# One copy moved from GpSimd to ScalarE, five matmul passes reordered, one small operation of the end moved to ScalarE

### What is the reference?

```python
# x: 4096 x 128, adj: 4096 x 4096 of zeros and ones (diagonal one), W: 128 x 128, b: one number
y = jnp.linalg.norm(x, axis=-1, keepdims=True)
A = x @ x.T / (y @ y.T)
A = jnp.tanh(A * b / 8.0) * 8.0
A = jnp.exp(A) * adj
A = A / jnp.sum(A, axis=-1, keepdims=True)
r = x + (A @ x) @ W.T + bias
out = (r - mean(r)) / sqrt(var(r) + 1e-5)      # over the last axis
```

### Which lines change?

Three things. For the nine queued units ScalarE, not GpSimd, copies the second half of the straight tile into DH, one step later, after the exp of the first half of the next unit; GpSimd then waits for it before the subtraction. In the five steps whose unit two before is on the diagonal, so that there is no accX pass between the transposes, the low pass into accD comes right after the high pass and ahead of the last two transposes. The variance of the first five row blocks is scaled and epsilon added by ScalarE at the end of step 34 instead of by VectorE at the start of step 35.

```diff
--- before.py
+++ after.py
@@ -136,7 +136,8 @@
         s_E = sem("s_E")
         s_mD = sem("s_mD")
         s_mX = sem("s_mX")
-        s_HD = sem("s_HD")
+        s_HDP = sem("s_HDP")
+        s_HDA = sem("s_HDA")
         s_LD = sem("s_LD")
         s_PT = sem("s_PT")
         s_HX = sem("s_HX")
@@ -165,6 +166,7 @@
         s_rstdC = sem("s_rstdC")
         s_oC = sem("s_oC")
         s_early = sem("s_early")
+        s_spread = sem("s_spread")
         s_oP = sem("s_oP")
 
         block = ctx.enter_context(nc.Block())
@@ -183,6 +185,9 @@
             t.pair = k < a
             t.split = a >= 2 and (a, k) != places[-1]
             t.d = sum(o.split for o in units)
+            t.highA = g in QUEUED
+            t.dA = sum(o.highA for o in units)
+            t.dP = 2 * t.d - t.dA
             t.q = sum(o.pair for o in units)
             t.queued = g in QUEUED
             t.m = sum(o.queued for o in units)
@@ -403,11 +408,15 @@
                     part = slice(2 * h, 2 * h + 2)
                     if t.queued and h == 1:
                         low_queued(t, 1)
-                    pool.wait_ge(s_mD, 2 * t.g + h + 1)
-                    nc.gpsimd.tensor_copy(DH[t.d % 2][:, part, :], M[slot(t.tileD)][:, part, :]).then_inc(s_HD, 1)
+                    if h == 0 or not t.highA:
+                        pool.wait_ge(s_mD, 2 * t.g + h + 1)
+                        nc.gpsimd.tensor_copy(DH[t.d % 2][:, part, :], M[slot(t.tileD)][:, part, :]).then_inc(s_HDP, 1)
                     if t.queued and h == 0:
                         low_queued(t, 0)
-                    pool.wait_ge(s_HD, 2 * t.d + h + 1)
+                    if h == 1 and t.highA:
+                        pool.wait_ge(s_HDA, t.dA + 1)
+                    else:
+                        pool.wait_ge(s_HDP, t.dP + h + 1)
                     nc.gpsimd.tensor_tensor(DL[t.d % 2][:, part, :], M[slot(t.tileD)][:, part, :],
                                             DH[t.d % 2][:, part, :], ALU.subtract).then_inc(s_LD, 1)
 
@@ -435,7 +444,7 @@
                         nc.gpsimd.tensor_tensor(part, part, bc(xmean, J, D), ALU.subtract).then_inc(s_xc, 1)
             for n in range(NB - 1):
                 if n < LATE:
-                    pool.wait_ge(s_early, 12)
+                    pool.wait_ge(s_early, 11)
                 else:
                     pool.wait_ge(s_rstd, n - LATE + 1)
                 rows = block_of(ORDER[n])
@@ -518,6 +527,13 @@
                 act.wait_ge(s_mX, 2 * t.q + h + 1)
                 nc.scalar.activation(XSH[:, part, :], M[slot(t.tileX)][:, part, :], ACT.Copy).then_inc(s_XSH, 1)
 
+            def high_D(t):
+                part = slice(2, C)
+                if t.d >= 2:
+                    act.wait_ge(s_aggD, t.g - 1)
+                act.wait_ge(s_mD, 2 * t.g + 2)
+                nc.scalar.activation(DH[t.d % 2][:, part, :], M[slot(t.tileD)][:, part, :], ACT.Copy).then_inc(s_HDA, 1)
+
             def mean(J):
                 act.wait_ge(s_xb, J + 1)
                 for m in range(C * J, C * J + C):
@@ -543,10 +559,11 @@
             for g in range(UNITS):
                 t, p1 = units[g], unit(g - 1)
                 for h in range(2):
-                    if g not in FINISH:
+                    if g not in FINISH or h == 0:
                         exponentials(t, h)
-                    elif h == 0:
-                        exponentials(t, 0)
+                    if h == 0 and p1 is not None and p1.queued:
+                        high_D(p1)
+                    if g in FINISH and h == 0:
                         exponentials(t, 1)
                     if t.queued and h == 1:
                         high_queued(t, 0)
@@ -577,6 +594,11 @@
                     mean(MEAN.index(g))
                 if g in FINISH and FINISH[g] < LATE:
                     variance(FINISH[g])
+                if g == UNITS - 2:
+                    done = slice(0, C * LATE)
+                    act.wait_ge(s_ssy, LATE)
+                    nc.scalar.activation(std[:, done], var[:, done], ACT.Identity, scale=1.0 / D, bias=epsc[:, :]) \
+                        .then_inc(s_spread, 1)
             def variance_of_chunk(c):
                 m = C * LASTBLOCK + c
                 act.wait_ge(s_yC, c + 1)
@@ -780,21 +802,19 @@
             def rstd_of_first_blocks():
                 done = slice(0, C * LATE)
                 i32 = mybir.dt.int32
-                dve.wait_ge(s_ssy, LATE)
-                nc.vector.tensor_scalar(std[:, done], var[:, done], 1.0 / D, EPS, ALU.mult, ALU.add).then_inc(s_early, 1)
-                dve.wait_ge(s_early, 1)
+                dve.wait_ge(s_spread, 1)
                 nc.vector.tensor_scalar(bits[:, done], std[:, done].bitcast(i32), 1, None, ALU.logical_shift_right) \
                     .then_inc(s_early, 1)
-                dve.wait_ge(s_early, 2)
+                dve.wait_ge(s_early, 1)
                 nc.vector.tensor_scalar(near[:, done].bitcast(i32), bits[:, done], -1.0, 1597463007.0, ALU.mult, ALU.add) \
                     .then_inc(s_early, 1)
                 for n in range(3):
-                    dve.wait_ge(s_early, 3 * n + 3)
+                    dve.wait_ge(s_early, 3 * n + 2)
                     nc.vector.scalar_tensor_tensor(step[:, done], near[:, done], -0.5, std[:, done], ALU.mult, ALU.mult) \
                         .then_inc(s_early, 1)
+                    dve.wait_ge(s_early, 3 * n + 3)
+                    nc.vector.tensor_tensor(step[:, done], step[:, done], near[:, done], ALU.mult).then_inc(s_early, 1)
                     dve.wait_ge(s_early, 3 * n + 4)
-                    nc.vector.tensor_tensor(step[:, done], step[:, done], near[:, done], ALU.mult).then_inc(s_early, 1)
-                    dve.wait_ge(s_early, 3 * n + 5)
                     nc.vector.scalar_tensor_tensor((near, near, rstd)[n][:, done], step[:, done], 1.5, near[:, done],
                                                    ALU.add, ALU.mult).then_inc(s_early, 1)
 
@@ -947,8 +967,10 @@
                     pe.wait_ge(s_acc, previous_close(t).addD + 1)
                 for c in range(C):
                     m = C * t.k + c
-                    if c % 2 == 0:
-                        pe.wait_ge(s_HD, 2 * t.d + c // 2 + 1)
+                    if c == 2 and t.highA:
+                        pe.wait_ge(s_HDA, t.dA + 1)
+                    elif c % 2 == 0:
+                        pe.wait_ge(s_HDP, t.dP + c // 2 + 1)
                     nc.tensor.matmul(accD[:, :], vH[:, m, :], DH[t.d % 2][:, c, :], start=t.opens and c == 0,
                                      stop=False)
                     nc.tensor.matmul(accD[:, :], vL[:, m, :], DH[t.d % 2][:, c, :], start=False, stop=False)
@@ -1065,6 +1087,9 @@
                     high_D(p1)
                 elif p1 is not None and g > 1:
                     whole_D(p1)
+                alone = p1 is not None and p1.split and p2 is not None and not p2.pair
+                if alone:
+                    low_D(p1)
                 if p2 is not None and p2.pair and not soon:
                     high_X(p2)
                 if p1 is not None and p1.turned and g not in FINISH:
@@ -1075,7 +1100,7 @@
                     turned(p1, 1)
                 if p2 is not None and p2.pair and not soon:
                     low_X(p2)
-                if p1 is not None and p1.split:
+                if p1 is not None and p1.split and not alone:
                     low_D(p1)
                 if p1 is not None and p1.turned and g in FINISH:
                     turned(p1, 2)
```

### Where does the old version spend its time?

How to read it: one execution, slowest core, us unless ns; L and a number is a source line. 1 busy time by engine, 2 the same in 40 slices (tenths; PEclk the granted TensorE clock), 3 DMA queues, 4 the chain that set the end, 5 groups by cost and what they waited for, 6 DMA issues and landing times.

```text
span 346.0 us, 4911 instructions
## 1 busy us (share of the span) xinstructions
PE 323.3 (93%) x1700; PEld 176.6 (51%) x1700; DVE 256.1 (74%) x385; ACT 243.2 (70%) x413; POOL 280.1 (81%) x207
## 2 busy tenths in 40 slices
PE   5689989989998999998899998999999999999985
PEld 5445545545454554554455454545545455464545
DVE  4998977678657876578588388868777768686795
ACT  5757777657865886679568658866949469586674
POOL 2921279568999899999998999999899979879772
PEclk9999999999999999999999999999999999999999
DMA  7999859616398639919793896679878997823024
GB/s 208 417 396 422 327 221 355 231 52 243 74 332 353 244 63 313 425 52 304 230 387 112 199 378 243 251 160 361 311 148 331 256 333 238 289 48 75 1 103 142
DMA packets 51000, 83.29 MB, mean 241 GB/s; under 512 B 39072, under 2 KB 39840, under 8 KB 42784
## 3 DMA queue, kind: packets, MB, share of 16 engines
q1 hardware_dynamic: 50832, 82.91, 70.2%
q10 hardware_dynamic: 144, 0.07, 0.1%
HBM read 71.43 MB, written 2.10 MB: 213 GB/s over the span
## 4 chain that ended last, share of the span: by engine, by line
PE 44%; POOL 25%; ACT 15%; DVE 10%; issue 6%; POOLq 0%; DVEq 0%; ACTq 0%
PE S L903 14%; POOL DL L411 11%; POOL XSL L396 11%; ACT S L502 5%; PE accD L960 5%; PE TZ L927 5%; DVE M L742 3%; PE accX L979 3%; PE accX L978 3%; ACT XH L511 3%; ACT S L504 3%; PE accD L954 3%; PE accD L952 3%; ACT XSH L519 3%; POOL DH L407 3%
## 5 line engine op out<-in xcount | busy, mean ns | idle before, releaser
L411 POOL TENSOR_TENSOR DL<-M,DH 128x1024 f16<-128x1024 f32 x64 | 136.5, 2132 | 4.4
L502 ACT ACTIVATE S<-S,scale 128x1024 f32<-128x1024 f32 x72 | 78.6, 1092 | 71.9 <-PE S L903 71.9
L733 DVE SCALAR_TENSOR_TENSOR M<-S,M 128x1024 f32<-128x1024 f32 x56 | 68.2, 1218 | 52.6 <-ACT S L504 52.5
L742 DVE SCALAR_TENSOR_TENSOR M<-S,M 128x1024 f32<-128x1024 f32 x72 | 87.3, 1214 | 12.1 <-ACT S L504 11.9
L407 POOL CAST DH<-M 128x1024 f16<-128x1024 f32 x64 | 66.4, 1038 | 30.7 <-DVE M L742 30.3
L504 ACT ACTIVATE S<-S 128x1024 f32<-128x1024 f32 x72 | 72.6, 1008 | 2.4
L903 PE MATMUL S<-xhi 128*128 128x512 f16 x144 | 54.6, 379 | 4.0 <-DVE M L742 2.5
L903 PE MATMUL S<-xlo,xhi 128*128 128x512 f16 x144 | 54.6, 379 | 0.0
L903 PE MATMUL S<-xhi,xlo 128*128 128x512 f16 x144 | 54.6, 379 | 0.0
L511 ACT ACTIVATE XH<-TZ 128x512 f16<-128x512 f32 x76 | 41.6, 596 | 16.1 <-PE TZ L927 16.1
L748 DVE TENSOR_TENSOR XL<-TZ,XH 128x512 f16<-128x512 f32 x76 | 48.6, 680 | 3.4 <-ACT XH L511 3.2
(11 more groups left out here) (127 smaller groups left out, 344.2 us busy)
## 6 DMA issues: line engine op xcount, KB each, us to landing
M<-in_adj SPq DMA_DIRECT2D x64, 1024.0 KB, 7.1
xrow<-in_x SPq DMA_DIRECT2D x8, 256.0 KB, 5.2
xT<-in_xt SPq DMA_DIRECT2D x8, 256.0 KB, 6.9
out<-xrow SPq DMA_DIRECT2D x7, 256.0 KB, 2.2
out<-xrow SPq DMA_DIRECT2D x3, 64.0 KB, 1.5
XH<-XSH SPq DMA_TRANSPOSE x9, 4.3
XL<-XSL SPq DMA_TRANSPOSE x9, 4.3
wrow<-in_wt SPq DMA_DIRECT2D x1, 64.0 KB, 3.1
```

The source lines that it names most:

```text
L411: nc.gpsimd.tensor_tensor(DL[t.d % 2][:, part, :], M[slot(t.tileD)][:, part, :], DH[t.d % 2][:, part, :], ALU.subtract).then_inc(s_LD, 1)
L502: nc.scalar.activation(half, half, ACT.Tanh, scale=scale[:, :]).then_inc(s_tanh, 1)
L733: nc.vector.scalar_tensor_tensor(tile, S[:, part, :], PSCALE, tile, ALU.mult, ALU.mult) \
L742: nc.vector.scalar_tensor_tensor(tile, S[:, part, :], PSCALE, tile, ALU.mult, ALU.mult) \
```

### How long did it take before?

| what | value |
|---|---|
| time, median of 3 runs | 348.13 us (347.73 to 348.17) |
| profiled execution: its own time, and its span | 347.9 us, 346.0 us |
| PE, POOL busy | 323.3 us (93%), 280.1 us (81%) |
| DVE, ACT busy | 256.1 us (74%), 243.2 us (70%) |
| granted clock of TensorE | 1.0 |
| GpSimd copy DH, mean (64 of them) | 1.038 us |
| GpSimd subtraction DL, mean (64 of them) | 2.132 us |
| ScalarE copy XSH at 265.12 us (128 x 1024, fp32 to fp16) | 1.05 us |
| four low matmuls into accD in the chain of waits | 0.86 us |
| step after the queued unit at 265 us: exp of half 0 | 270.70 to 271.71 us |
| tanh of half 1, exp of half 1 there | from 271.62, from 272.73 us |
| masks X and D of half 1 there | from 274.01, from 275.14 us (1.21 us each) |
| first cosine matmul of half 1 of the next unit there | 277.54 us |

### Did it help?

Change in run time: -1.7%.

The kernel after took 342.0 us (341.91 to 342.12, 4 runs), the kernel before, measured beside it, 348.14 us (347.73 to 348.17, 4 runs). The ratio is 0.983, with a 95% interval from 0.9818 to 0.9842: 1.7% faster, about 6 us. The forecast was 345.3 us, so half of the gain was missed, and the time lies under the range (343.8 to 347.4 us). The profiled execution has a span of 340.1 us, against 346.0 us.

A forecast was written before the change was run, and what follows sets the result against it. The prediction took TensorE to bound the kernel, so only its waits could be won: 2.0 us from the low passes, 0.4 from the copies and 0.5 at the end, 2.9 us off 348.1, giving 345.3 us (343.8 to 347.4).

The forecast's parts named there:

- What bounds the kernel: Whole kernel: TensorE bounds it, busy 323.3 of 346.0 us; the change can bring only its few waits.
- The moved low passes: Five steps whose unit two before is diagonal: low matmuls fill TensorE's transpose wait, 0.4 us each, 2.0 us.
- The copies: Nine queued units: 0.4 us stall covered, later masks cancel it after seven; 0.8 us kept, 0.4 us lost, net 0.4 us.
- The mechanism that the forecast named: Next unit's second half: ScalarE's copy makes tanh and exp 1 us later, so the last two masks too.
- The FINISH steps: Two last queued units, in the finishing steps: about 0.2 us lost each.
- The end: VectorE's 1.42 us operation: 0.2 us gained if the next inherits its wait, up to 1.2 us if not; 0.5 us taken.
- The sum: Whole kernel: 2.0 + 0.4 + 0.5 = 2.9 us off 348.1 us, predicted 345.3 us.
- The strongest way to the other side: After seven units ScalarE's copy delays last masks further, 0.5 us each, unabsorbed: 348.9 us; slower by over 0.2%: chance 0.08.

The follow-up runs named there:

- the four experiments: Kernel before with copies alone 343.93 us, passes alone 346.23 us; kernel after with copy behind both halves 355.57 us, one more ScalarE operation behind each copy 345.11 us.

### Why was the prediction right in direction and wrong in size?

The forecast was 345.3 us; it became 342.0 us. The main cause of the gain is that the last GpSimd subtraction of a queued unit (the low part DL of the straight tile) no longer holds TensorE up. In the kernel before it ended after TensorE wanted it, nine times, since GpSimd had to make the copy DH in front of it; in the kernel after one such wait is left. ScalarE now makes that copy, and the subtraction starts up to 0.87 us sooner. With the nine copies alone the kernel took 343.93 us beside 347.96 us: 4.0 of the 6 us.

- **What bounds the kernel.** Said: TensorE, busy 323.3 of 346.0 us, so only its waits can be won. Right: its busy time stayed (323.6 us) and the span fell by 5.9 us.
- **The moved low passes.** Said: the 0.86 us of matmuls fit into the 1.31 us wait for VectorE's XL, but the next cosines' second half is then held by the last mask, so 0.4 us in each of five steps, 2.0 us. Right: 0.39 us per step in the trace, 1.95 us. What the forecast left out is that in the step after queued unit 16 TensorE then meets GpSimd sooner and loses 0.39 us again. With the passes alone moved the kernel took 346.23 us, 1.7 us off, and TensorE's wait for DH there grew by 0.39 us; in the kernel after, that step gained 0.70 us instead of the 1.09 us that it gained with the copies alone.
- **The copies: the step that failed.** Said: the copy gives 0.4 us back each time, but delays the last masks of the next unit by about 1.15 us (from 276.35 to 277.5 us), as much as the room before TensorE wants them, so nothing is gained after seven of nine units, and in total 0.4 us. Measured: 3.6 us in the kernel after (4.0 us with the copies alone). The mask delay was mis-sized. In the kernel before the last mask started 4.44 us after the exp of the first half (275.14 - 270.70), in the kernel after 5.16 us (271.04 - 265.88): 0.72 us later. TensorE, with its wait of 0.39 us gone (0.23 us in the profile's bracket, which leaves out 0.16 us by which matmuls are shown to overlap), wanted the mask 0.80 us later than it used to be ready (277.54 - 0.39 - 276.35). So it came 0.08 us in time, where the forecast had it 0.35 us late.
- **Why the masks moved by 0.72 and not by 1.15 us.** The forecast had tanh and exp 1 us later and the masks 1.15 us. ScalarE's tanh moved by 0.95 us, as one copy occupies its queue for that long (266.80 to 267.75) and not for its 1.05 us. The Trainium skill ("ScalarE: Activation LUTs", "What ACT_TABLE_LOAD costs") states 186 ns plus 0.833 ns per element for an operation with immediate scale and bias, and that back-to-back ones overlap by about 93 ns; that makes an estimate of 0.95 us, and the trace agrees. The other 0.23 us were in VectorE's queue: in the kernel before its mask X of the second half began at 274.01 us, 0.27 us after the exp had ended at 273.74. The forecast passed ScalarE's delay on to the masks in full, as if this gap were a latency from ScalarE to VectorE. It was the tail of VectorE's mask before it (272.88 + 1.22 = 274.10 us), that is, room: in the kernel after the mask begins 0.03 us after the exp (269.87 to 269.90).
- **How little room was left** is shown by a further ScalarE operation of 128 x 512 elements behind each copy, which takes 0.52 us of its queue: the kernel then took 345.11 us, and six of the nine steps lost 0.5 us each. Half of the gain hangs on half a microsecond in the right place. The mechanism that the forecast named was there, and its size was not.
- **The FINISH steps.** Said: 0.2 us lost in each of two. Measured: 0.26 and 0.24 us gained, in part by the same error. The masks do hold TensorE there, for 0.43 us from start to start (0.27 us in the bracket), but the wait for DL that they replace had cost 0.68 us (0.52 us in the bracket), not the 0.4 us of the other steps.
- **One step left out.** After queued unit 16 TensorE waited in the kernel before for GpSimd's DH as well as for DL (0.20 and 0.74 us), as GpSimd was behind: its copy DH ran only from 165.00 to 166.04 us, while TensorE had begun the high pass at 164.87. With the copies alone that step gave 1.09 us, not 0.4.
- **The end.** Said: 0.2 us if the wait of VectorE's long operation passes on to the next, up to 1.2 us if not, 0.5 us taken. Measured: 0.2 us; the wait passed on. From the start of the last unit's second half of cosines to the end took 18.54 to 18.55 us in all three kernels that left the operation on VectorE and 18.33 to 18.34 us in all three that moved it.
- **The sum.** The terms 2.0, 0.4 and 0.5 us taken off 348.1 us make 345.2 us, where the forecast says 345.3; seven times 0.5 us on top of that is 348.8 us, where it says 348.9. Neither changes the range.
- **The strongest way to the other side**, a ScalarE that delays the masks by more than reckoned, did not occur; the ScalarE operation added behind each copy shows what it would have been worth, 0.5 us per step in six steps.

A general shortage of GpSimd does not explain the result: with the same nine copies on ScalarE, but behind both halves of the next unit, the kernel took 355.57 us, slower than before the change, and TensorE waited for the copy and again for the subtraction behind it.

### What carries over to other kernels?

When one operation in a chain moves to another engine, what pays is how much sooner the last operation of the chain can start, and what it costs is read from the room of the work behind it in the new engine's queue; busy shares (here 81% of GpSimd and 70% of ScalarE in the kernel before) tell neither. Measure that room from the end of each operation to the start of its consumer, and ask whether the consumer's engine was still busy in between: if so, the gap is room, not latency. When terms of a few tenths cancel in a step that recurs nine times, give the term its own uncertainty times nine; the two sides here, 0.4 us gained or none, were worth 3 us.

### What did the runs show of the hardware?

A short tensor_scalar of VectorE (128 x 20) that began while GpSimd was subtracting lasted until just after GpSimd's end. In the kernel before it was the one on the variance, 1.42 us from 328.36 us to 329.78, while the subtraction on GpSimd ended at 329.74. In the kernel after that operation is gone, and the next one, on integers, takes its place in the wait. The subtraction of the kernel before, then the rows of the kernel after:

```profile
327.61 2.13 POOL L411 TENSOR_TENSOR DL<-M,DH 128x1024 f16<-128x1024 f32 x1
...
322.85 1.24 DVE L806 TENSOR_SCALAR bits<-std 128x20 int32<-128x20 int32 x1
324.12 0.18 DVE L809 TENSOR_SCALAR near<-bits 128x20 int32<-128x20 int32 x1
...
321.93 2.13 POOL L420 TENSOR_TENSOR DL<-M,DH 128x1024 f16<-128x1024 f32 x1
```

It ends at 324.09 us, the subtraction at 324.06. The same operation took 0.18 us in the kernel before, when GpSimd was idle. Near the end of the kernel before, the same is seen in a row of four equal operations: four tensor_scalar of 128 x 128 took 0.28, 0.56, 0.29 and 0.29 us, and the second is the only one that began while GpSimd was at work.

```profile
341.67 0.56 DVE L856 TENSOR_SCALAR xrow<-xrow,rstd 128x128 f32<-128x128 f32 x1
...
341.11 1.04 POOL L442 TENSOR_TENSOR xrow<-xrow,rstd 128x512 f32<-128x512 f32 x1 [2.88 <-DVE rstd L803]
```

GpSimd's operation ends at 342.15 us. The Trainium skill ("SBUF — State Buffer", "Who interferes with whom") states that a tensor_scalar of VectorE can take the port pair that it shares with GpSimd, and that whichever comes second is blocked until the first has finished; both traces agree with it, and so do those of the four experiments, where the same operations last 1.24 or 1.42 us and 0.56 us. No run here took GpSimd's work away at that place, so the cause is argued from these coincidences and not shown by an experiment.
